# Gate rows of sixteen dense experts: from a selecting matmul to DMA loads from DRAM

## Chip, cores and metric

One Trainium2 chip runs the program on 8 cores. Each core has TensorE, VectorE, ScalarE and GpSimd, and SyncE (SP), which here only issues DMA. The metric is the device time of the slowest core in microseconds. Cores 2b and 2b + 1 both compute the first layers of batch b in full and split its last layers; no data passes between cores.

## The reference

Four blocks, each an attention over a 77-token context and a feed-forward part, with a layer norm ahead of each and a residual behind it. Input x is 4 x 512 x 128, fp32. Only the first feed-forward part is touched:

```python
logits = -dist2 + jnp.einsum('bld,ed->ble', x, rw) + rb
topv, topi = jax.lax.top_k(logits, TOP_K)
w = jax.nn.softmax(topv, axis=-1)
hidden = jax.nn.gelu(jnp.einsum('bld,efd->blef', x, w1) + b1, approximate=False)
exp_out = jnp.einsum('blef,edf->bled', hidden, w2) + b2
sel = jnp.take_along_axis(exp_out, topi[..., None], axis=2)
fused = jnp.sum(w[..., None] * sel, axis=2)
```

There are 16 experts with 512 hidden units, and each token uses 4. The kernel computes all 16 for all 512 tokens of a batch and multiplies each by its gate, which is zero where the expert wasn't chosen.

## The kernel before

The 512 tokens of a batch are two threads of two 128-token tiles. Each stage (X0, F0a, F0, N1, X1, ...) is a generator per engine, and one merged order, `ORDER`, made from weights per step, says which thread's step comes next; all engines follow the same order. Within an engine instructions run strictly in that order, and waits on other engines are semaphore counts found by label (`after(...)`).

F0a is the router. For each thread s VectorE makes the 16 gates of each token (`cw`, L1613), with tokens on the partitions. The gates are needed the other way round, since an expert's output has features on the partitions and tokens along the row: each gate row must stand on all 128 partitions. Before the change this goes as follows. VectorE splits `cw` into three bf16 parts (`c3`, L1620 and L1623), whose sum is the fp32 gate. TensorE transposes them (L745), ScalarE copies them to `c3T` (L1228). For each expert TensorE multiplies with a selector `sel` (L808), which sums the three parts of row e onto all partitions, and VectorE copies the result from PSUM to `cb` (named `gate_rows`, L1657). The selector is made from `pick` at the start, on GpSimd and VectorE.

F0 runs the experts, even ones in thread 0 and odd ones in thread 1, each over all 512 tokens. Every fp32 product is made of three matmuls with operands split in a high and a low part. Per expert:
- TensorE: 12 matmuls of 512 columns for the hidden layer (L771), 12 for the output (L786), and the gate row (L808).
- ScalarE: four gelus (L1244), one high part of the hidden layer (L1253), the high parts of the weights (L1130).
- VectorE: a cast (L1632) and two subtractions (L1634, L1649) for the parts of the hidden layer, 128 x 1024 each, then the gate row's copy (L1657), then output plus bias times gate (L1664, label "gated").
- GpSimd: the low parts of w1 and w2 (L1973), and the sum over experts (L2000, label "added"), all 128 x 512. The last two sums are VectorE's (L1671).

The tiles `cb` and `tmp` have two buffers each, by the expert's parity. VectorE also has two reductions over later weights in this stage (L1872).

SP loads the experts' weights into a ring of four: load n waits until the w2 part of expert n - 4 is made. Ahead of load 4 it waits for the values of X1, writes them to DRAM and reads them back in another layout (`repack`); behind load 8 stands the 2 MB load of later head weights. The changed waits are all in this loop, in `router`, and in `gated`.

After F0 the summed output is transposed back (L564) and added to x, and the norm and the attention X1 follow.

Of the kernel before, what the change touches and what calls it, by code (L numbers as in the profile page):

```python
# [16 lines left out]
F32 = mybir.dt.float32  # L17
# [199 lines left out]
def network(nc, plan, x, small, heads1, heads3F, experts, rows, bias, out):  # L217
    with ExitStack() as ctx:
# [9 lines left out]
        identb = sb("identb", [P, P], BF16)  # L228
# [4 lines left out]
        pick = sb("pick", [P, E0], BF16)  # L233
        sel = sb("sel", [P, E0, P], BF16)
# [78 lines left out]
        c3 = sb("c3", [P, THREADS, T, P], BF16)  # L313
        c3T = sb("c3T", [P, THREADS, HALF], BF16)
# [42 lines left out]
        values_out, values_in = sem("values_out"), sem("values_in")  # L357
        by_rows = nc.dram_tensor("values_by_rows", (H16 * KEYS, D), F32, kind="Internal").ap()
# [13 lines left out]
        def expert_in(n):  # L372

            return w_in[n % RING], 16 * (n // RING + 1)

# [53 lines left out]
        with nc.Block() as block:  # L429
            @block.sync  # L430
            def _(sp):
# [19 lines left out]

                for n in range(EXPERTS_ALL):
                    if n == RING:
                        repack("X1", 1)
# [5 lines left out]
                    sp.dma_start(ring[:, n % RING, :], experts[n]).then_inc(w_in[n % RING], 16)  # L460
                    if n == E0 // 2:
                        for g in range(THREADS):
                            sp.wait_ge(*after("values made", "X1", g))
                        sp.dma_start(hp[:, :], heads3F).then_inc(heads3F_in, 16)
# [7 lines left out]
            def _(pe):  # L472
# [230 lines left out]
                def router(st, s):  # L703
# [37 lines left out]
                    if st == "F0a":  # L741
                        ybb = yb[:, s, :].bitcast(BF16)
                        pe.wait_ge(*after("gate parts", s))
                        for k in range(T):
                            ins = nc.tensor.transpose(ybb[:, k * P:(k + 1) * P], c3[:, s, k, :], identb[:, :])  # L745
                    else:
                        pe.wait_ge(*after("expert probs", s, st))
                        for k in range(T):
                            ins = nc.tensor.transpose(yb[0:E1, s, k * P:(k + 1) * P], pr[:, s * T + k, :], ident[:, :])
# [3 lines left out]
                def experts(st, s):  # L753
# [39 lines left out]
                    for i in range(F0_EACH + 1):  # L793
# [6 lines left out]
                        if i < F0_EACH:  # L800

                            e = i * THREADS + s
                            if i == 0:
                                for p in range(THREADS):
                                    pe.wait_ge(*after("read", p, "y", "F0a", "gates"))
                                pe.wait_ge(*after("sel"))
# [242 lines left out]
            def _(act):  # L1049
# [165 lines left out]
                def router(st, s):  # L1215
# [183 lines left out]
            def _(dve):  # L1399
# [53 lines left out]
                def attention(st, s):  # L1453
# [116 lines left out]
                def router(st, s):  # L1570
# [553 lines left out]
```

## Time and profile before

| | |
|---|---|
| Median of 3 runs | 480.47 us (478.77 to 481.8) |
| Profiled execution, its own time | 482.35 us |
| Its span, slowest core (7) | 480.6 us (all cores 472.9 to 480.6) |
| TensorE busy | 366.4 us (76%) |
| VectorE busy | 347.4 us (72%) |
| ScalarE busy | 208.0 us (43%) |
| GpSimd busy | 175.5 us (37%) |
| Mean granted TensorE clock, die 0 and die 1 | 0.873 and 0.845 |

Busy shares are averages over stages with different limits, so they don't say what bounds one stage. The chain of waits does: it goes back from the last instruction, at each step to what released it. The timeline then shows one stretch, instruction by instruction. PE, DVE, ACT and POOL are TensorE, VectorE, ScalarE and GpSimd.

### The profile page before, as it was taken

The numbers are of one execution on the slowest core, as the hardware profiler recorded it, in microseconds if no ns is written. First come the engines' busy times: TensorE is split into PE (matmuls) and PEld (weight loads), VectorE is DVE, ScalarE is ACT, GpSimd is POOL, SyncE is SP. The second block draws the span as 40 slices with busy tenths as digits, with TensorE's granted clock in tenths as the row PEclk, the third lists the DMA queues.
The fourth block names the chain that finished last, engine by engine and source line by source line (L and its number), as shares of the span: only waits on it lengthen the run. The fifth ranks groups of instructions, "written<-read, shape, count | busy, mean of one in ns | idle before, by whom it ended". The sixth has DMA issues, their size and how long they took to land.

```text
span 480.6 us, 6241 instructions; the slowest of 8 cores (472.9 to 480.6 us)
## 1 busy us (share of the span) xinstructions
PE 366.4 (76%) x1916; PEld 277.4 (58%) x1916; DVE 347.4 (72%) x1265; ACT 208.0 (43%) x526; POOL 175.5 (37%) x139
## 2 busy tenths in 40 slices
PE   5789969999999758888859995143434577889955
PEld 2578846777777534676839983032332244457935
DVE  6893266999999985936985016999999983176462
ACT  1454458777777702422413432233443313464222
POOL 5252302687888741533023200255555520000030
PEclk9999789888889996995778997566677597999999
DMA  8700050153322210000101400000000000000000
GB/s 216 253 1 2 1 175 17 48 215 133 89 88 87 89 44 0 2 0 1 27 28 32 144 1 1 1 0 1 3 1 1 0 1 1 0 1 1 1 1 11
DMA packets 8695, 20.62 MB, mean 43 GB/s; under 512 B 606, under 2 KB 5078, under 8 KB 8407
## 3 DMA queue, kind: packets, MB, share of 16 engines
q1 hardware_dynamic: 8643, 20.23, 13.4%
q8 instruction: 15, 0.25, 0.2%
q14 instruction: 17, 0.14, 0.1%
q10 hardware_dynamic: 20, 0.01, 0.0%
HBM read 19.15 MB, written 1.08 MB: 42 GB/s over the span
## 4 chain that ended last, share of the span: by engine, by line
DVE 45%; PE 41%; issue 8%; ACT 3%; DMA 1%; POOL 1%; SPq 0%; DVEq 0%; ACTq 0%
DVE head_weights L1493 11%; DVE m8b L1488 6%; DVE hidden_low L1649 4%; PE scores L771 4%; PE result L647 4%; PE turned L786 3%; PE result L962 3%; PE scores L938 3%; PE scores L599 2%; DVE gated L1708 2%; DVE probabilities L1511 2%; DVE m L1706 2%; PE scores L972 2%; DVE m8a L1488 2%; DVE mx L1509 2%
## 5 line engine op out<-in xcount | busy, mean ns | idle before, releaser
L1973 POOL TENSOR_TENSOR w_low<-expert_ring,w_high 128x512 fp32r<-128x512 f32 x32 | 56.7, 1790 | 38.1 <-ACT w_high L1130 38.1
L620 PE MATMUL turned<-ident,probabilities 128*128 128x128 f32 (+2 forms) x130 | 23.9, 311 | 58.5 <-POOL probabilities L1947 47.4
L620 PEld LDWEIGHTS turned<-ident,probabilities 128*128 128x128 f32 (+2 forms) x130 | 16.0, 154 | 69.0 <-issue 57.5
L1244 ACT ACTIVATE big<-scores,small_weights 128x512 f32<-128x512 f32 x64 | 42.1, 683 | 26.2 <-PE scores L771 25.6
L1918 POOL TENSOR_TENSOR rstd<-ve,minus_half 128x2 f32<-128x2 f32 (+1 forms) x16 | 10.8, 673 | 114.8 <-DVE ve L1422 114.8
L1168 ACT ACTIVATE big<-turned 128x384 f32<-128x384 f32 (+2 forms) x40 | 20.2, 513 | 46.5 <-PE turned L620 46.5
L647 PE MATMUL result<-values_X_X,big 128*128 128x128 f32 x260 | 39.1, 305 | 1.4 <-ACT big L1168 1.4
L1493 DVE MATCH_REPLACE8 head_weights<-m8b,head_weights 128x77 f32<-128x77 f32 x192 | 40.1, 219 | 0.0
L647 PEld LDWEIGHTS result<-values_X_X,big 128*128 128x128 f32 x260 | 36.6, 219 | 3.9 <-ACT big L1168 3.4
L1962 POOL TENSOR_TENSOR probabilities<-probabilities,rs 128x616 f32<-128x616 f32 (+1 forms) x20 | 22.1, 1112 | 39.2 <-DVE rs L1524 39.2
L1634 DVE TENSOR_TENSOR hidden_low<-big,hidden_high 128x1024 fp32r<-128x1024 f32 x16 | 32.2, 2015 | 0.5
L1649 DVE TENSOR_TENSOR hidden_low<-big,hidden_high 128x1024 fp32r<-128x1024 f32 x16 | 29.5, 1845 | 2.6 <-ACT hidden_high L1253 2.6
L771 PE MATMUL scores<-x_high,w_high 128*128 128x512 f32 x64 | 29.9, 468 | 1.1 <-ACT big L1244 1.1
L786 PE MATMUL turned<-hidden_high,w_high 128*128 128x512 f32 x64 | 26.7, 417 | 4.9 <-DVE gated L1664 4.9
L487 PE MATMUL turned<-onesb 128*128 128x512 bf16 x74 | 24.8, 474 | 5.8 <-DVE gated L1708 3.3
L1488 DVE MAX8 m8b<-head_weights 128x8 f32<-128x77 f32 x192 | 29.0, 219 | 0.0
L1177 ACT ACTIVATE probabilities<-scores,minus_peak 128x77 f32<-128x77 f32 x64 | 14.7, 343 | 31.2 <-DVE minus_peak L1497 31.2
L599 PE MATMUL scores<-keys_X_X,gate_rows 128*128 128x308 f32 x64 | 23.1, 496 | 4.8 <-ACT probabilities L1177 4.1
L2000 POOL TENSOR_TENSOR yT<-yT,gated 128x512 f32<-128x512 f32 x14 | 24.0, 1716 | 7.0 <-DVE gated L1664 6.4
L771 PE MATMUL scores<-x_low,w_high 128*128 128x512 f32 x64 | 26.5, 413 | 0.0
L771 PE MATMUL scores<-x_high,w_low 128*128 128x512 f32 x64 | 26.5, 413 | 0.0
L786 PE MATMUL turned<-hidden_low,w_high 128*128 128x512 f32 x64 | 26.0, 407 | 0.0
(258 smaller groups left out, 923.5 us busy)
## 6 DMA issues: line engine op xcount, KB each, us to landing
expert_ring<-in_experts SPq DMA_DIRECT2D x24, 512.0 KB, 3.6
head_weights<-in_heads SPq DMA_DIRECT2D x1, 2048.0 KB, 14.3
head_weights<-in_heads3F SPq DMA_DIRECT2D x1, 2048.0 KB, 9.4
small_weights<-in_small SPq DMA_DIRECT2D x1, 832.0 KB, 7.9
values_by_rows<-values_X_X SPq DMA_DIRECT2D x1, 616.0 KB
values_X_X<-values_by_rows SPq DMA_DIRECT2D x1, 576.0 KB
values_by_rows<-values_X_X SPq DMA_DIRECT2D x1, 308.0 KB
small_weights<-in_small SPq DMA_DIRECT2D x1, 302.0 KB, 4.4
```

The lines of the kernel that those rows point to most:

```text
L487: nc.tensor.matmul(bank(s, b), onesb[:, :], onesb[:, :].unsqueeze(1).to_broadcast([P, TILES, P]), start=True, stop=True)
L599: ins = nc.tensor.matmul(bank(s, b)[:, 0:4 * KEYS], query[:, s, k * P:(k + 1) * P], K[st][:, c:c + 4 * KEYS], start=True, stop=True)
L620: ins = nc.tensor.transpose(tb[0:rows, s, (c - c0) * P:(c - c0 + 1) * P], probs[:, s, u // 2, c * P:c * P + rows], ident[:, :])
L647: ins = nc.tensor.matmul(yb[:, s, tile * P:(tile + 1) * P], turned_tile(s, tile)[0:rows, c, :], values_of(st)[0:rows, c * D:(c + 1) * D], ...
L771: ins = nc.tensor.matmul(sc[:, s, f % 2, :], w, m, start=(n == 0), stop=(n == 2))
L786: ins = nc.tensor.matmul(tb[:, s, :], w, m, start=(f == n == 0), stop=(f == FT - 1 and n == 2))
L1244: nc.scalar.activation(big[:, s, (slot_ + f) * SEQ:(slot_ + f + 1) * SEQ], sc[:, s, f % 2, :], ACT.Gelu, bias=bias1(e, f)).then_inc(*a.tic ...
L1488: nc.vector.max(m8[:, s, h, :], src).then_inc(*v.tick())
L1493: nc.vector.match_replace(work, m8[:, s, h, :], src, TAKEN).then_inc(*v.tick())
L1634: nc.vector.tensor_tensor(low, src, exact(high), ALU.subtract).then_inc(*v.tick(*label))
L1649: nc.vector.tensor_tensor(hl[:, p, own], src, exact(hh[:, p, own]), ALU.subtract)\
L1973: nc.gpsimd.tensor_tensor(low[:, n % 2, :], raw(n, part), exact(high[:, n % 2, :]), ALU.subtract)\
```

## The change

The three bf16 parts, the bf16 transposes, the selector and all that makes it, the 16 gate-row matmuls and the 16 copies from PSUM are gone. Instead TensorE transposes the fp32 gates (two transposes per thread), ScalarE copies them to `gates_by_expert` (16 partitions x 512), SP writes that tile to a DRAM scratch, and for each expert loads its row of 2 KB onto all 128 partitions of `cb`. The first two rows are loaded right after the write, the others behind the weight load of expert e + 4. The X1 repack now stands behind the first two rows, ahead of load 6 and no longer ahead of load 4.

```diff
+                def gate_row_load(e):
+                    if e >= THREADS:
+                        sp.wait_ge(*after("gated", e - THREADS))
+                    sp.dma_start(cb[:, e % THREADS, :], gate_rows_dram[e:e + 1, :].to_broadcast([P, SEQ]))\
+                        .then_inc(row_in[e % THREADS], 16)
                 for n in range(EXPERTS_ALL):
-                    if n == RING:
+                    if n == RING + THREADS:
+                        for s in range(THREADS):
+                            half = slice(s * HALF, (s + 1) * HALF)
+                            sp.wait_ge(*after("gates by expert", s))
+                            sp.dma_start(gate_rows_dram[:, half], gates_by_expert[:, half]).then_inc(gates_out, 16)
+                        sp.wait_ge(gates_out, 16 * THREADS)
+                        for e in range(THREADS):
+                            gate_row_load(e)
                         repack("X1", 1)
...
                     sp.dma_start(ring[:, n % RING, :], experts[n]).then_inc(w_in[n % RING], 16)
+                    if RING + THREADS <= n < E0 + RING:
+                        gate_row_load(n - RING)
...
-                    if st == "F0a":
-                        ybb = yb[:, s, :].bitcast(BF16)
-                        pe.wait_ge(*after("gate parts", s))
-                        for k in range(T):
-                            ins = nc.tensor.transpose(ybb[:, k * P:(k + 1) * P], c3[:, s, k, :], identb[:, :])
...
+                    pe.wait_ge(*after("expert probs", s, st))
+                    for k in range(T):
+                        gates = cw[:, s, k, :] if st == "F0a" else pr[:, s * T + k, :]
+                        ins = nc.tensor.transpose(yb[0:n, s, k * P:(k + 1) * P], gates, ident[:, :])
...
-                            claim(s, "y", st, "row", e)
-                            nc.tensor.matmul(yb[:, s, :], sel[:, e, :], c3T[:, :, :].rearrange("p s q -> p (s q)"),
-                                             start=True, stop=True).then_inc(*t.tick("gate row in", e))
...
-                        nc.scalar.activation(c3T[:, s, :], yb[:, s, :].bitcast(BF16)[:, 0:HALF], ACT.Copy)\
-                            .then_inc(*a.tick())
+                        nc.scalar.activation(gates_by_expert[:, s * HALF:(s + 1) * HALF], yb[0:E0, s, 0:HALF],
+                                             ACT.Copy).then_inc(*a.tick("gates by expert", s))
...
-                        dve.wait_ge(*after("pick"))
-                        nc.vector.tensor_copy(sel[:, :, :], pick[:, :].unsqueeze(2).to_broadcast([P, E0, P]))\
-                            .then_inc(*v.tick("sel"))
...
-                        for k in range(3):
-                            part = c3[:, s, :, k * E0:(k + 1) * E0]
-                            dve.wait_ge(*v.now())
-                            nc.vector.tensor_copy(part, cw[:, s, :, :]).then_inc(*v.tick("gate parts", s))
-                            if k < 2:
-                                dve.wait_ge(*v.now())
-                                nc.vector.tensor_tensor(cw[:, s, :, :], cw[:, s, :, :], part, ALU.subtract)\
-                                    .then_inc(*v.tick())
...
-                        dve.wait_ge(*after("gate row in", e))
-                        nc.vector.tensor_copy(cb[:, p, :], yb[:, p, :]).then_inc(*v.tick())
-                        read(p, "y", st, "row", e)
+                        dve.wait_ge(*gate_row(e))
                         dve.wait_ge(*after("expert out", e))
```

At the start also go: the memsets of `c3` and `c3T` on VectorE, and on GpSimd the memsets of `identb` and `pick`, three selects for `pick` and one for `identb`.

## Rows read from the trace of the kernel before

**Rows 1.** Chain of waits, 60 to 185 us: shares by line.

```profile
by line: issue 21.9%; DVE hidden_low L1649 17.1%; PE scores L771 16.4%; PE turned L786 11.7%; DVE gate_rows L1657 5.9%; DVE hidden_high L1632 5.0%; DVE hidden_low L1634 2.5%; ACT big L1244 2.2%; PE scores L599 1.9%; DVE gated L1664 1.7%; DV
```

**Rows 2.** Timeline, one steady expert: start us, us, engine, line, operation, out<-in, shapes, count.

```profile
127.17 0.68 DVE L1632 CAST hidden_high<-big 128x1024 fp32r<-128x1024 f32 x1
127.33 1.67 POOL L2000 TENSOR_TENSOR yT<-yT,gated 128x512 f32<-128x512 f32 x1 [0.42 <-DVE gated L1664]
127.89 2.19 DVE L1634 TENSOR_TENSOR hidden_low<-big,hidden_high 128x1024 fp32r<-128x1024 f32 x1
128.96 4.49 POOL L1973 TENSOR_TENSOR w_low<-expert_ring,w_high 128x512 fp32r<-128x512 f32 x2
130.01 2.30 DVE L1649 TENSOR_TENSOR hidden_low<-big,hidden_high 128x1024 fp32r<-128x1024 f32 x1
132.23 0.68 DVE L1657 COPY gate_rows<-result 128x512 f32<-128x512 f32 x1
133.04 0.75 DVE L1664 SCALAR_TENSOR_TENSOR gated<-turned,small_weights,gate_rows 128x512 f32<-128x512 f32 x1
133.71 0.68 DVE L1632 CAST hidden_high<-big 128x1024 fp32r<-128x1024 f32 x1
```

**Rows 3.** Timeline: one VectorE and one GpSimd operation, the other engine not in the way.

```profile
73.44 1.23 DVE L1649 TENSOR_TENSOR hidden_low<-big,hidden_high 128x1024 fp32r<-128x1024 f32 x1 [0.95 <-ACT hidden_high L1253]
...
79.72 1.28 POOL L1973 TENSOR_TENSOR w_low<-expert_ring,w_high 128x512 fp32r<-128x512 f32 x1 [3.90 <-ACT w_high L1130]
```

**Rows 4.** Timeline, VectorE: first and thirteenth gate product, and the two reductions.

```profile
85.61 0.75 DVE L1664 SCALAR_TENSOR_TENSOR gated<-turned,small_weights,gate_rows 128x512 f32<-128x512 f32 x1
...
109.66 1.26 DVE L1872 TENSOR_REDUCE qsum<-small_weights 128x1 f32<-128x512 f32 x2
...
165.79 0.75 DVE L1664 SCALAR_TENSOR_TENSOR gated<-turned,small_weights,gate_rows 128x512 f32<-128x512 f32 x1
```

**Rows 5.** Timeline of TensorE, and busy times by engine; last three: granted clock, DMA share, GB/s.

```profile
104.88 0.43 PE L771 MATMUL scores<-x_high,w_high 128*128 128x512 f32 x1
...
111.46 0.43 PE L771 MATMUL scores<-x_high,w_high 128*128 128x512 f32 x1
...
123.62 0.39 PE L771 MATMUL scores<-x_high,w_high 128*128 128x512 f32 x1
...
124.53 0.39 PE L771 MATMUL scores<-x_low,w_high 128*128 128x512 f32 x1
...
107.00:110.00 3.00, 3.00 (x13) 2.51 (x12) 2.97 (x3) 2.91 (x5) 1.56 (x1) 0.81 0.94 395
```

**Rows 6.** Timeline: end of the router stage.

```profile
61.07 0.18 DVE L1620 CAST c<-cw 128x32 bf16<-128x32 f32 x1
...
62.13 0.27 DVE L1625 MEMSET yT<- 128x256 f32 x1
...
66.61 0.43 DVE L1634 TENSOR_TENSOR x_low<-xnT,x_high 128x256 fp32r<-128x256 f32 x1
...
67.18 0.76 PE L771 MATMUL scores<-x_high,w_high 128*128 128x512 f32 x1
```

**Rows 7.** Timeline: the last experts.

```profile
168.26 2.25 POOL L1973 TENSOR_TENSOR w_low<-expert_ring,w_high 128x512 fp32r<-128x512 f32 x1
...
170.78 1.22 DVE L1649 TENSOR_TENSOR hidden_low<-big,hidden_high 128x1024 fp32r<-128x1024 f32 x1
...
175.87 0.69 DVE L1671 TENSOR_TENSOR yT<-yT,gated 128x512 f32<-128x512 f32 x1
```

**Rows 8.** DMA issues (count, KB each, median us to landing), and SP's waits.

```profile
expert_ring<-in_experts SPq DMA_DIRECT2D x24, 512.0 KB, 3.6
head_weights<-in_heads SPq DMA_DIRECT2D x1, 2048.0 KB, 14.3
...
SPq L447 <- DMA values_by_rows<-values_X_X: 7.7, 2, 4.5
```

**Rows 9.** Timeline, VectorE at the start: the operation behind the selector's copy.

```profile
14.24 0.80 DVE L1509 TENSOR_REDUCE mx<-scores 128x8 f32<-128x616 f32 x1 [0.17 <-PE scores L599]
```

More of the change, by code:

```diff
@@ L227, in network @@
         ident = sb("ident", [P, P])
-        identb = sb("identb", [P, P], BF16)
         ones = sb("ones", [P, P])
@@ L232, in network @@
         headmask = sb("headmask", [P, H16])
-        pick = sb("pick", [P, E0], BF16)
-        sel = sb("sel", [P, E0, P], BF16)
         onesb = sb("onesb", [P, P], BF16)
@@ L312, in network @@
         cw = sb("cw", [P, THREADS, T, E0])
-        c3 = sb("c3", [P, THREADS, T, P], BF16)
-        c3T = sb("c3T", [P, THREADS, HALF], BF16)
+        gates_by_expert = sb("gates_by_expert", [E0, SEQ])
         dn = sb("dn", [P, THREADS, 2, T])
@@ L357, in network @@
         values_out, values_in = sem("values_out"), sem("values_in")
+        gates_out = sem("gates_out")
+        row_in = [sem(f"gate_row_in{p}") for p in range(THREADS)]
+        gate_rows_dram = nc.dram_tensor("gates_by_row", (E0, SEQ), F32, kind="Internal").ap()
         by_rows = nc.dram_tensor("values_by_rows", (H16 * KEYS, D), F32, kind="Internal").ap()
@@ L374, in expert_in, with gate_row @@
             return w_in[n % RING], 16 * (n // RING + 1)
+        def gate_row(e):
+            return row_in[e % THREADS], 16 * (e // THREADS + 1)
         def raw(n, part):
@@ L740, in router @@
                     keep_busy(s, "y", "gates " + st)
-                    if st == "F0a":
-                        ybb = yb[:, s, :].bitcast(BF16)
-                        pe.wait_ge(*after("gate parts", s))
-                        for k in range(T):
-                            ins = nc.tensor.transpose(ybb[:, k * P:(k + 1) * P], c3[:, s, k, :], identb[:, :])
[L746 to L749, printed above, removed]
+                    pe.wait_ge(*after("expert probs", s, st))
+                    for k in range(T):
+                        gates = cw[:, s, k, :] if st == "F0a" else pr[:, s * T + k, :]
+                        ins = nc.tensor.transpose(yb[0:n, s, k * P:(k + 1) * P], gates, ident[:, :])
                     ins.then_inc(*t.tick("gates turned", s, st))
@@ L799, in experts @@
                             hidden(i + 1, 1)
[L800 to L806, printed above, removed]
-                            claim(s, "y", st, "row", e)
-                            nc.tensor.matmul(yb[:, s, :], sel[:, e, :], c3T[:, :, :].rearrange("p s q -> p (s q)"),
-                                             start=True, stop=True).then_inc(*t.tick("gate row in", e))
                         yield
@@ L1662, in gated @@
                             dve.wait_ge(*after("added", e - THREADS))
-                        dve.wait_ge(*v.now())
                         nc.vector.scalar_tensor_tensor(tmp[:, p, :], tb[:, p, :], bias2(e), cb[:, p, :],
@@ L1849, in _ @@
                 nc.vector.memset(minus_half[:, :], -0.5).then_inc(*v.tick("minus half"))
-                nc.vector.memset(c3[:, :, :, :], 0.0).then_inc(*v.tick())
-                nc.vector.memset(c3T[:, :, :], 0.0).then_inc(*v.tick())
                 for m in (top, lg):
@@ L2031, in _ @@
                 nc.gpsimd.memset(ident[:, :], 0.0).then_inc(*g.tick())
-                nc.gpsimd.memset(identb[:, :], 0.0).then_inc(*g.tick())
-                nc.gpsimd.memset(pick[:, :], 0.0).then_inc(*g.tick())
                 nc.gpsimd.memset(onesb[:, :], 1.0).then_inc(*g.tick())
@@ L2042, in _ @@
                                         base=7, pattern=[[8, H16]], channel_multiplier=-1).then_inc(*g.tick("headmask"))
-                for k in range(3):
-                    nc.gpsimd.affine_select(out=pick[:, :], in_=pick[:, :], compare_op=ALU.not_equal, fill=1.0,
-                                            base=-E0 * k, pattern=[[-1, E0]], channel_multiplier=1)\
-                        .then_inc(*g.tick("pick"))
-                    pool.wait_ge(*g.now())
-                for m in (ident, identb):
-                    nc.gpsimd.affine_select(out=m[:, :], in_=m[:, :], compare_op=ALU.not_equal, fill=1.0, base=0,
-                                            pattern=[[-1, P]], channel_multiplier=1).then_inc(*g.tick("ident"))
+                nc.gpsimd.affine_select(out=ident[:, :], in_=ident[:, :], compare_op=ALU.not_equal, fill=1.0, base=0,
+                                        pattern=[[-1, P]], channel_multiplier=1).then_inc(*g.tick("ident"))
                 nc.gpsimd.affine_select(out=upto[:, :], in_=upto[:, :], compare_op=ALU.is_ge, fill=0.0, base=0,
```

## The prediction

> **What bounds the kernel now.** I read the chain of waits first, cut to the stage of the dense experts (60 to 185 us): its largest shares are issue, the VectorE line L1649, the TensorE lines of the two products, and L1657, the copy of the gate row that the change removes [rows 1]. So VectorE is on the path, and the removed line is on it.
>
> Then the timeline of one steady expert, VectorE and GpSimd together [rows 2]. The expert runs from the cast at 127.17 to the next cast at 133.71: 6.54 us. VectorE has no gap in it: cast 0.68, two subtractions of 2.19 and 2.30, gate copy 0.68, product with the gate 0.75. But a subtraction of the same size took 1.23 us where GpSimd was idle, and one of GpSimd's 1.28 us where VectorE did nothing that slows it [rows 3]. In the steady expert they take turns: GpSimd's sum starts at 127.33, and the cast must first end at 127.85. The subtraction issued at 127.89 ends at 130.08, one GpSimd and one VectorE duration later. GpSimd's pair ends at 133.45, which is 1.14 after the second subtraction's end at 132.31: its last operation ran wholly behind it, beside the copy and the product, both of which read PSUM. One resource is thus handed between the two engines from 127.17 to 133.45, 6.28 us of every 6.54, and is free for only 0.26.
>
> Last TensorE [rows 5]. From 104.88 to 111.46 it issued 25 matmuls (24 and the gate row) in 6.58 us while its clock, at the upper of its levels, was granted at 0.81. So 24 cost 6.58 x 24 / 25 = 6.32. At the full grant four take 124.53 - 123.62 = 0.91, so 24 take 5.46.
>
> **The change, part by part.** The sum is made against the profiled execution's 482.35 us (span 480.6 and 1.75 around it). The median of the runs is 480.47. I subtract the same gain from both.
>
> *Router stage.* Per thread VectorE loses three casts and two subtractions, from 61.07 to the memset at 62.13, which is 1.06 us [rows 6]. The second thread's five are the same. Both lie in a stretch with VectorE busy back to back up to the split of x, whose end at 66.61 + 0.43 = 67.04 releases the first product at 67.18. 2 x 1.06 = **2.1**. The transposes turn from two bf16 into two fp32 of 16 columns on the stationary side, with the two fillers behind them. They were at most 0.97 (66.21 to 67.18) and I leave that length alone. If only the first thread's operations were covered by its logits the gain is 1.0: bounds 1.0 and 2.2. ScalarE's copy to the new tile is as large per partition as the old one: nothing.
>
> *Steady experts.* Each loses the copy (0.68) on VectorE and one matmul of 0.26 on TensorE. By VectorE alone the period would be 6.54 - 0.68 = 5.86; by TensorE 5.46 to 6.32; by the shared turns it can't be below 6.28, for the three GpSimd operations, the cast and the two subtractions are all still there. The copy's 0.68 was time in which GpSimd ran undisturbed. Without it the next cast meets GpSimd's last operation and waits: that is what is late next. I take 6.28, which the throttled TensorE nearly equals. From the first gate product to the thirteenth, 85.61 to 165.79, there are 80.2 us for 12 periods, one of them with the two reductions of 1.26 in it [rows 4]. After: 12 x 6.28 = 75.4, and of the reductions all but the 0.4 of slack that VectorE then has (6.28 - 5.86), 0.9: 76.3, with 0.3 for hand-overs 76.6. Gain **3.6**. Bounds: 12 x 5.86 + 1.3 = 71.6 (gain 8.6) and nothing.
> The Trainium skill, in SBUF — State Buffer (Who interferes with whom), has it that a VectorE operation with two SBUF inputs and a GpSimd operation that reads SBUF hold the shared pair for the whole instruction, one after the other. Taken with whole recorded durations (0.68 + 2 x 1.23 + 3 x 1.28 = 6.98) that would forbid the 6.54 that the trace shows, so some of GpSimd's recorded duration lies outside its turn; by the rule taken so, the stage would gain nothing, the third case below.
>
> *Tail.* The last three copies are on the chain (0.68 each). Without the first, the subtraction at 170.78 comes to about 170.1 and meets GpSimd's operation, which runs to 168.26 + 2.25 = 170.51 [rows 7]: 0.4 is given back. The first sum on VectorE then waits for GpSimd's last one, about 172.9, and three operations follow (0.69 + 0.75 + 0.69, with gaps 2.3): 175.1 against 176.56. Gain **1.4**, bounds 0.7 and 2.2.
>
> *DMA.* Added: two writes of 16 KB, and 16 loads of 256 KB. The nearest row is the expert's 512 KB at 3.6 us; the far bound is the 14.3 of the 2 MB load [rows 8]. On SP's queue a row load stands behind the expert load for e + 4 and waits for the product of e - 2. Row 9 as example: the product of expert 7 is the one at 133.04, and the w2 part of expert 9 is done with GpSimd's pair at 133.45 [rows 2]. SP issues then, so 3.6 + 3.6 and half a microsecond of issue land it at about 141, and its product comes two periods after that of expert 7, near 145.6. Margin 4.5. The first rows: gates at about 65, a write (as the repack's, whose two waits were 7.7 in all), then two loads, all before 76; needed at about 83 (85.61 less 2.1). The repack is moved behind them, to about 70 to 76, and its result is first used behind the experts, after 170. Expert loads 4 and 5 are issued earlier, load 6 waits as before for the w2 part of expert 2, made after the first gate product. Queued behind the new waits on SP are only expert loads, used a period or more later. All this costs nothing while the margin stands.
> By DMA: Bandwidth & Descriptors (Anatomy of one DMA) of the Trainium skill a row load would be an estimated 2.6 us (2.0 fixed and 0.26 MB at 436 GB/s), and the margin 1 us larger.
>
> *Start.* Gone: the selector's copy on VectorE, two memsets, four GpSimd selects. The next VectorE operation waits 0.17 for TensorE's scores with the copy still there [rows 9], so nothing is gained. TensorE's first fillers begin some 1 us earlier and then wait for weights: nothing.
>
> Sum: 2.1 + 3.6 + 1.4 = 7.1. 482.35 - 7.1 = 475.25 for the profiled execution, 480.47 - 7.1 = **473.4** for the median.
>
> **The rivals.**
> 1. *VectorE's copy is saved whole*, since turns are rearranged or overlap: 2.1 + 8.6 + 2.0 = 12.7, 467.8. For: VectorE is back to back [rows 2]. Against: the free 0.26, and TensorE's 6.32.
> 2. *The period becomes TensorE's or is not shortened at all*: the denser matmuls are granted less, or the turns fill whatever is left (6.4 to 6.54 a period). 2.1 + 0 to 1.7 + 1.0 gives 3.1 to 4.8, 476.5. For: 6.32 is already above 6.28 and the slowest of 8 cores is timed. Against: the full pace near 124 [rows 5].
> 3. *Late gate rows, slower than before.* VectorE waits in order at each gate product, and behind it stand the cast and subtraction that TensorE waits for. The loop is: product of e - 2, SP, expert load, row load, product of e. It sets the period once it exceeds two periods, 12.6 us, and makes the kernel slower once over 2 x 6.54 + 2 x 3.5 / 12 = 13.7, since 3.5 is saved in the router stage and tail. If a row landed in 14.3 instead of 3.6, the loop would be 18 and the period 9: 12 x 2.5 = 30, less 3.5, 507. Against: 3.6 for twice the bytes. For: 128 reads of one 2 KB row on each of 8 cores is a pattern that the trace doesn't hold.
> 4. *Given back later*: the following stages start at another point of TensorE's clock grant. At most some us either way; it widens the range by 2.
>
> **The numbers.** Forecast 0.50, rival 1 0.15, rival 2 0.26, rival 3 0.05, rival 4 alone 0.04. A change under 1% (4.8 us) can't be told from none here. The forecast's own range is 5 to 9.5 gained, nearly all over 4.8: 0.47. Rival 1: 0.15. Rival 2 is mostly below: 0.06 above. Rival 4: half within. Faster 0.69, same 0.25, slower 0.06. The range from 467.5 (rival 1's value) to 477.8 (rival 2 with its smaller gain) leaves out rival 3 and the outer edges, under 0.2.
>
> **What would show it.** Right: steady periods of 6.25 to 6.35 between gate products, cast or subtractions that grow (the cast from 0.68 to about 1.1), GpSimd with almost no idle time in 100 to 160, and no wait of VectorE on a DMA. First product of the stage near 65. Rival 1: periods of 5.9. Rival 2: TensorE without idle at a grant near 0.81. Rival 3: VectorE's gate products waiting for the gate-row load. The prediction is wrong if the cast stays at 0.68 and GpSimd idles, or if periods stay at 6.54.

## The result and the profile after

The changed kernel takes 477.1 us in the median of 15 runs, the kernel before 482.0 in as many beside it. The ratio is 0.989, with a 95% interval of 0.986 to 0.993: about 5.2 us or 1.1% faster, where 7.1 had been forecast. The ratio leaves out one run of the changed kernel, of 492.1 us, in which one die ran at a lower clock. The profiled execution took 475.51 us with a span of 473.8.

Spans and granted clocks of the cores, from the view of the cores after the change:

```profile
core 0: 466.6 us, clock 0.868
...
core 2: 473.8 us, clock 0.856
...
die 0 (median of its cores): 469.7 us, clock 0.862
die 1 (median of its cores): 470.6 us, clock 0.862
```

The slowest core is core 2 now and was core 7 before, so I compare all eight cores. From each core's VectorE timeline I took four times: the first gate product, the thirteenth, the end of the last sum over the experts, and the span. Means over the 8 cores, of two profiles of each of the two kernels (the second pair are e10 and e11 below):

| stretch | before | before again | after | after again |
|---|---|---|---|---|
| to the first gate product | 83.3 | 82.5 | 79.3 | 80.6 |
| first to thirteenth product | 79.1 | 79.5 | 75.1 | 75.5 |
| thirteenth product to last sum | 11.1 | 10.9 | 11.7 | 12.1 |
| behind the experts | 302.1 | 301.2 | 304.0 | 301.9 |
| span | 475.6 | 474.1 | 470.1 | 470.2 |

The gain lies in the first two rows; the last two of the four stretches give some back. Below, "the stretch" is the second row and "the tail" the third. The chain of waits from 60 to 170 us after, shares by line, answers to [rows 1]:

```profile
by line: POOL w_low L1958 34.6%; POOL yT L1985 15.3%; PE scores L784 13.9%; DMA expert_ring<-in_experts 9.0%; PE turned L799 7.7%; DMA gate_rows<-gates_by_row 4.6%; issue 3.0%; ACT big L1247 2.9%; ACT w_high L1133 2.1%; ACT hidden_high L125
```

VectorE has gone from the top of the chain and GpSimd stands there with half of it. Two DMA lines have come in: a load of expert weights, and the new row load. One steady expert of the changed kernel, the timeline of VectorE (start, duration, line, operation), to be laid beside [rows 2]:

```profile
121.88 2.31 DVE L1639 TENSOR_TENSOR hidden_low<-big,hidden_high 128x1024 fp32r<-128x1024 f32 x1
124.12 0.74 DVE L1651 SCALAR_TENSOR_TENSOR gated<-turned,small_weights,gate_rows 128x512 f32<-128x512 f32 x1
124.78 1.12 DVE L1622 CAST hidden_high<-big 128x1024 fp32r<-128x1024 f32 x1
125.93 2.20 DVE L1624 TENSOR_TENSOR hidden_low<-big,hidden_high 128x1024 fp32r<-128x1024 f32 x1
128.06 2.33 DVE L1639 TENSOR_TENSOR hidden_low<-big,hidden_high 128x1024 fp32r<-128x1024 f32 x1
130.31 0.74 DVE L1651 SCALAR_TENSOR_TENSOR gated<-turned,small_weights,gate_rows 128x512 f32<-128x512 f32 x1
```

and GpSimd's of the same stretch:

```profile
123.07 3.98 POOL L1958 TENSOR_TENSOR w_low<-expert_ring,w_high 128x512 fp32r<-128x512 f32 x2
127.19 2.11 POOL L1985 TENSOR_TENSOR yT<-yT,gated 128x512 f32<-128x512 f32 x1
129.25 4.00 POOL L1958 TENSOR_TENSOR w_low<-expert_ring,w_high 128x512 fp32r<-128x512 f32 x2
```

From product to product it is 6.19 us. The copy is gone, and the cast has grown from 0.68 to 1.12. GpSimd has almost no idle time left: 0.14 between the pair and the sum, and none elsewhere, since on the page the operation behind the sum begins 0.05 before the sum ends.

The three waits of VectorE on a row, in the same timeline:

```profile
111.64 0.75 DVE L1651 SCALAR_TENSOR_TENSOR gated<-turned,small_weights,gate_rows 128x512 f32<-128x512 f32 x1 [1.00 <-DMA gate_rows<-gates_by_row]
...
162.18 0.75 DVE L1651 SCALAR_TENSOR_TENSOR gated<-turned,small_weights,gate_rows 128x512 f32<-128x512 f32 x1 [0.90 <-DMA gate_rows<-gates_by_row]
...
165.66 0.75 DVE L1651 SCALAR_TENSOR_TENSOR gated<-turned,small_weights,gate_rows 128x512 f32<-128x512 f32 x1 [1.94 <-DMA gate_rows<-gates_by_row]
```

They are the products of experts 5, 14 and 15. SP's issues of the last two rows, GpSimd's last weight part and the product of expert 13, in order of time:

```profile
156.30 0.33 SPq L476 DMA_DIRECT2D expert_ring<-in_experts  x1
156.68 0.43 SPq L458 DMA_DIRECT2D gate_rows<-gates_by_row  x1
...
158.73 1.47 POOL L1958 TENSOR_TENSOR w_low<-expert_ring,w_high 128x512 fp32r<-128x512 f32 x1 [0.75 <-ACT w_high L1133]
158.99 0.74 DVE L1651 SCALAR_TENSOR_TENSOR gated<-turned,small_weights,gate_rows 128x512 f32<-128x512 f32 x1
...
160.22 0.33 SPq L476 DMA_DIRECT2D expert_ring<-in_experts  x1
160.60 0.43 SPq L458 DMA_DIRECT2D gate_rows<-gates_by_row  x1
```

The DMA view (count, KB each, median us to landing):

```profile
expert_ring<-in_experts SPq DMA_DIRECT2D x24, 512.0 KB, 4.9
gate_rows<-gates_by_row SPq DMA_DIRECT2D x16, 256.0 KB, 5.3
head_weights<-in_heads SPq DMA_DIRECT2D x1, 2048.0 KB, 14.5
head_weights<-in_heads3F SPq DMA_DIRECT2D x1, 2048.0 KB, 13.9
```

The product of expert 13 has freed row 15's buffer at 159.73, but SP issues row 15 only at 160.60: it stands behind a weight load, and that one waits for GpSimd's last weight part, which ends at 160.20. The row landed 5.0 us after its issue. All eight cores have such a wait in the tail, 1.3 to 2.8 us in sum on each.

### The profile page after: what moved, and what is told of

It is laid out like the page before. It is cut to its first block, busy times and chain, and to the rows that moved or that the text cites. A ratio compares the mean times of both kernels' runs of the same rounds, so it can differ in the third digit from the quotient of the medians.

```text
span 473.8 us, 6184 instructions; the slowest of 8 cores (466.6 to 473.8 us)
## 1 busy us (share of the span) xinstructions
PE 364.8 (77%) x1900; PEld 274.2 (58%) x1900; DVE 339.2 (72%) x1236; ACT 208.0 (44%) x526; POOL 179.9 (38%) x133
## 4 chain that ended last, share of the span: by engine, by line
PE 39%; DVE 37%; POOL 13%; DMA 4%; ACT 4%; issue 3%; SPq 0%; POOLq 0%; DVEq 0%; ACTq 0%
DVE head_weights L1492 11%; POOL w_low L1958 8%; DVE m8b L1487 6%; PE result L665 4%; POOL yT L1985 4%; PE scores L784 3%; PE result L965 3%; PE scores L941 3%; PE scores L617 2%; DVE gated L1695 2%; DVE probabilities L1510 2%; DMA expert_ring<-in_experts 2%; DVE m L1693 2%; PE scores L975 2%; DVE m8a L1487 2%
## 5 line engine op out<-in xcount | busy, mean ns | idle before, releaser
L1639 DVE TENSOR_TENSOR hidden_low<-big,hidden_high 128x1024 fp32r<-128x1024 f32 x16 | 32.0, 2000 | 2.2 <-ACT hidden_high L1256 2.2
L1624 DVE TENSOR_TENSOR hidden_low<-big,hidden_high 128x1024 fp32r<-128x1024 f32 x16 | 32.3, 2020 | 0.5
L784 PE MATMUL scores<-x_high,w_high 128*128 128x512 f32 x64 | 27.3, 426 | 3.3 <-POOL w_low L1958 1.4
L1985 POOL TENSOR_TENSOR yT<-yT,gated 128x512 f32<-128x512 f32 x14 | 28.8, 2058 | 2.0
L784 PE MATMUL scores<-x_low,w_high 128*128 128x512 f32 x64 | 25.3, 395 | 0.0
L784 PE MATMUL scores<-x_high,w_low 128*128 128x512 f32 x64 | 25.3, 395 | 0.0
L799 PE MATMUL turned<-hidden_high,w_low 128*128 128x512 f32 x64 | 25.1, 392 | 0.0
```

The lines of the kernel that those rows point to most:

```text
L784: ins = nc.tensor.matmul(sc[:, s, f % 2, :], w, m, start=(n == 0), stop=(n == 2))
L799: ins = nc.tensor.matmul(tb[:, s, :], w, m, start=(f == n == 0), stop=(f == FT - 1 and n == 2))
L1624: nc.vector.tensor_tensor(low, src, exact(high), ALU.subtract).then_inc(*v.tick(*label))
L1639: nc.vector.tensor_tensor(hl[:, p, own], src, exact(hh[:, p, own]), ALU.subtract)\
L1985: nc.gpsimd.tensor_tensor(total, total, tmp[:, 1 - s, :], ALU.add)\
```

## The experiments

A turn is the time in which one of the two engines holds a resource that the other must then wait for. Theory after the result: (1) the steady period is the sum of six turns that VectorE and GpSimd take on one resource; (2) the tail is lost to late gate rows; (3) the router's five operations are worth 2.2. Rivals: the period is TensorE's or VectorE's own; the row load is slow because of what it reads; the time behind the experts is part of the effect. Numbers of stretches below are means over the 8 cores of one profile, as in the table.

**e1, the copy back.**

```diff
+                        dve.wait_ge(*after("gates turned", p, "F0a"))
+                        nc.vector.tensor_copy(spare[:, p, :], yb[:, p, :]).then_inc(*v.tick())
                         dve.wait_ge(*gate_row(e))
                         dve.wait_ge(*after("expert out", e))
+                        dve.wait_ge(*v.now())
```

> The changed kernel, with a copy of 128x512 from PSUM to a spare tile put back ahead of each gate product on VectorE (its result is read by nothing). Gate rows still come by DMA. Theory (the two engines take turns on one resource, six turns per expert; without the copy GpSimd is never idle, with it VectorE is back to back): the steady period goes from 6.19 back to about 6.55, so the stage from first to thirteenth gate product grows from 75.1 to about 79, the cast falls from 1.12 to 0.68 and GpSimd idles about 0.9 per expert again. Total about 4 us above the changed kernel, some 481. Rival (the period of 6.19 comes from TensorE's one matmul less, or from the DMA rows being there early): the copy changes nothing, 6.19 stays, total 477.

Measured: 482.48 us beside 480.49, ratio 1.004 (1.001 to 1.007). The stretch to the thirteenth product is 80.5. VectorE and then GpSimd, the same columns as above:

```profile
123.68 0.68 DVE L1648 COPY spare<-result 128x512 f32<-128x512 f32 x1
124.56 0.75 DVE L1655 SCALAR_TENSOR_TENSOR gated<-turned,small_weights,gate_rows 128x512 f32<-128x512 f32 x1 [0.20 <-PE scores L785]
125.23 0.68 DVE L1623 CAST hidden_high<-big 128x1024 fp32r<-128x1024 f32 x1
...
130.30 0.68 DVE L1648 COPY spare<-result 128x512 f32<-128x512 f32 x1
```

```profile
118.76 1.68 POOL L1989 TENSOR_TENSOR yT<-yT,gated 128x512 f32<-128x512 f32 x1 [0.49 <-DVE gated L1655]
120.41 4.50 POOL L1962 TENSOR_TENSOR w_low<-expert_ring,w_high 128x512 fp32r<-128x512 f32 x2
125.39 1.68 POOL L1989 TENSOR_TENSOR yT<-yT,gated 128x512 f32<-128x512 f32 x1 [0.48 <-DVE gated L1655]
```

The period is 6.62, the cast is 0.68 again and GpSimd waits for the product again. It is 0.08 longer than in the kernel before, and the stretch 1.5 longer than expected: the product starts 0.20 after the copy's end here and 0.13 after it in [rows 2]. With the copy VectorE's order sets the period, without it the turns do; DMA rows and the missing matmul give no steady gain of their own.

**e2, one turn nearly taken away.**

```diff
-                            nc.gpsimd.tensor_tensor(total, total, tmp[:, 1 - s, :], ALU.add)\
+                            nc.gpsimd.tensor_tensor(total[:, 0:8], total[:, 0:8], tmp[:, 1 - s, 0:8], ALU.add)\
```

The edit adds 8 columns instead of 512 of each operand, so the output lacks the rest of the sum.

> The changed kernel, with GpSimd's sum over experts done on 8 of 1024 columns only (the output leaves the rest out), so one of the six turns per expert is nearly gone. Theory of turns: the period falls by about one GpSimd operation, 1.1 us, to 5.1, and TensorE's 5.46 becomes the bound: 5.5 to 5.7 per expert, stage about 67 to 69 instead of 75. Rival (VectorE's own operations bound the stage, GpSimd only shares bandwidth and is not the bound): VectorE's subtractions still last 2.2, and the period stays within 0.2 of 6.19.

Measured in one run: 471.1 us, the stretch 67.6, so 5.6 per expert. VectorE:

```profile
124.23 0.93 DVE L1622 CAST hidden_high<-big 128x1024 fp32r<-128x1024 f32 x1 [0.65 <-PE turned L799]
125.19 2.20 DVE L1624 TENSOR_TENSOR hidden_low<-big,hidden_high 128x1024 fp32r<-128x1024 f32 x1
127.31 1.22 DVE L1639 TENSOR_TENSOR hidden_low<-big,hidden_high 128x1024 fp32r<-128x1024 f32 x1
128.45 0.74 DVE L1651 SCALAR_TENSOR_TENSOR gated<-turned,small_weights,gate_rows 128x512 f32<-128x512 f32 x1
129.52 1.08 DVE L1622 CAST hidden_high<-big 128x1024 fp32r<-128x1024 f32 x1 [0.33 <-PE turned L799]
```

One subtraction is back at 1.22 and the other still lasts 2.20, a whole GpSimd turn longer. VectorE now waits for TensorE, the next bound: its 24 matmuls take 5.46 at the full grant by [rows 5]. No operation of VectorE was touched, so its own work was not what set 6.19. The granted clock was 1.00 from 105 to 150 us on all eight cores, so the throttled TensorE, which could have stood beside the turns, didn't decide either.

**e3, the row ahead of the weights.** In SP's loop the two lines of the row load stand ahead of the ring's wait and load instead of behind them.

> The changed kernel, with SP issuing gate row e ahead of the weight load for expert e + 4 instead of behind it. Theory (the last rows are late because each stands behind a 512 KB load and behind that load's wait): VectorE's waits on the gate rows, 1.3 to 2.8 us per core in the tail and up to 1.0 in the middle, nearly vanish, the tail from thirteenth product to the last sum goes from 11.7 to about 9.7, total 2 us below the changed kernel, some 475. Rival (two row buffers are the limit: a row waits for the product two before it, and that wait is what is late): waits of over 1 us stay, total 477.

Measured: ratio 0.989 (0.986 to 0.992), the stretch 76.0 and the tail 11.3. A miss for my theory, which had said 9.7 for the tail. The order does what it can: row 15 is issued 0.03 after the product of expert 13 ends, and no longer 0.87, on all cores. That takes the waits on rows in the tail from 2.2 and 2.7 (means of the two profiles of the changed kernel) to 1.7. But every core still has a wait of 0.5 to 2.4 on the last row, since the product of expert 13 frees the buffer too late for a landing of 3.9 to 5.8. And the other order costs something, for weight load 9 now comes later behind the 2 MB load. From the view of ScalarE's waits on core 4, 90 to 160 us:

```profile
ACT w_high L1133 <- DMA expert_ring<-in_experts: 3.0, 1, 3.0
```

**e4, the copy on ScalarE, no DMA rows.** The kernel before, with the copy from PSUM as a ScalarE activation at the end of its step, ahead of which it waits for the row's matmul and the product two before:

```diff
+                            act.wait_ge(*after("gate row in", e))
+                            if e >= THREADS:
+                                act.wait_ge(*after("gated", e - THREADS))
+                            nc.scalar.activation(cb[:, s, :], yb[:, s, :], ACT.Copy).then_inc(*a.tick("gate row out", e))
```

> The kernel before, with the gate row's copy from PSUM done by ScalarE instead of VectorE; matmul with the selector, bf16 parts and SP's order as before, no gate row by DMA. Theory: the steady gain is the copy leaving VectorE and nothing else, so the period is about 6.2 to 6.3, the stage 75 to 76 and, with no late rows, the tail 9.7 instead of 11.1, while the router keeps its 2.2: total some 5 us below the kernel before, about 477, level with the changed kernel. Rival (ScalarE or the row matmul in the bank is late next): period 6.5 and 482.

Measured: 475.21 beside 480.49, ratio 0.988 (0.985 to 0.991). The stretch is 75.25, all cores within 0.1. The same steady gain thus comes without a byte of DMA, and the whole time is not above that of the changed kernel (ratio 0.989). The tail is 10.75, not 9.7: the last product waits 1.04 for ScalarE's copy of its row.

**e5, four row buffers.**

```diff
-                    if e >= THREADS:
-                        sp.wait_ge(*after("gated", e - THREADS))
+                    if e >= RING:
+                        sp.wait_ge(*after("gated", e - RING))
...
-                        for e in range(THREADS):
+                        for e in range(RING):
...
-                    if RING + THREADS <= n < E0 + RING:
-                        gate_row_load(n - RING)
+                    if RING + THREADS <= n < E0 + THREADS:
+                        gate_row_load(n - THREADS)
```

> The changed kernel with four gate-row buffers in a tile of their own: rows 0 to 3 are loaded right after the write, row e + 2 behind the weight load for expert e + 4, so a row is asked for two periods earlier. Theory (a row takes 4 to 6 us from issue to landing and the changed kernel leaves the last rows less than that): no wait of VectorE on a gate row anywhere, the tail from thirteenth product to the last sum falls from 11.7 to about 9.7, the stage keeps its 75; total some 2 us below the changed kernel, 475. Rival (the row loads crowd out the weight loads whenever they come): ScalarE waits for an expert's weights behind the 2 MB load, 1 to 3 us, the stage grows to 76 to 77 and the total stays at 477.

Measured: 474.46 beside 480.35, ratio 0.988 (0.987 to 0.990). The stretch is 75.0 and the tail 9.88, within 0.04 on all cores. The end of the tail:

```profile
164.99 0.69 DVE L1659 TENSOR_TENSOR yT<-yT,gated 128x512 f32<-128x512 f32 x1 [0.53 <-POOL yT L1986]
165.88 0.75 DVE L1652 SCALAR_TENSOR_TENSOR gated<-turned,small_weights,rows 128x512 f32<-128x512 f32 x1 [0.20 <-PE turned L800]
```

No core waits for a row. The tail that I had predicted is there once the rows are. In the total the intervals of this kernel and of the changed one (0.986 to 0.993) overlap, so the 2 us that I expected are seen in the tail and not in the time.

**e6, the cast on ScalarE,** on top of e5: ScalarE writes the first half of the high part as it does the second, behind its wait for the output of the expert two before.

> The kernel with four gate-row buffers, and the cast of the first half of the hidden layer moved from VectorE to ScalarE, so five turns per expert are left. Theory of turns: 6.19 less the cast's turn of about 0.7 gives 5.5, TensorE's 24 matmuls need 5.46 at the full grant, so 5.5 to 5.8 per expert, the stage 67 to 70, total some 469. Rival (ScalarE becomes the bound: 4.5 busy per 6 now, and 1.1 more, in a strict order with waits on TensorE): period 6.0 to 6.5, total 474 to 478.

Measured: 484.49, ratio 1.008 (1.005 to 1.012), slower. ScalarE, then VectorE:

```profile
123.54 1.06 ACT L1266 ACTIVATE hidden_high<-big 128x1024 fp32r<-128x1024 f32 x1 [1.14 <-PE turned L800]
...
130.22 1.06 ACT L1266 ACTIVATE hidden_high<-big 128x1024 fp32r<-128x1024 f32 x1 [1.11 <-PE turned L800]
```

```profile
124.74 1.23 DVE L1649 TENSOR_TENSOR hidden_low<-big,hidden_high 128x1024 fp32r<-128x1024 f32 x1 [1.15 <-ACT hidden_high L1266]
127.56 2.06 DVE L1653 TENSOR_TENSOR hidden_low<-big,hidden_high 128x1024 fp32r<-128x1024 f32 x1 [1.60 <-ACT hidden_high L1257]
```

The period is 6.68, a miss: I had expected 5.5 to 5.8, and even the rival no more than 6.5. ScalarE waits at the cast for TensorE's output, and the gelus and weight parts behind it wait too, so VectorE waits twice for ScalarE. A turn fewer gave nothing here: the operation had come behind a wait on another engine, and the sum of the turns was no longer what bound. This run therefore says nothing for or against the turns.

**e7, other data for the rows.**

```diff
-                    sp.dma_start(cb[:, e % THREADS, :], gate_rows_dram[e:e + 1, :].to_broadcast([P, SEQ]))\
+                    sp.dma_start(cb[:, e % THREADS, :], experts[e][:, 0:SEQ])\
```

> The changed kernel with each gate-row load reading 128 different pieces of 2 KB from the weights of expert e instead of 128 times the same 2 KB row (the gates are therefore replaced by weights, the output is not the reference's). Same bytes, same issues, same waits. Theory A (reading one row 128 times, on 8 cores, is what makes the load slow): time to landing falls from 5.3 to about 3.5, waits on rows in the tail nearly vanish. Theory B (the load is slow because it stands behind 512 KB and moves in 2 KB pieces): landing stays 5 to 5.5, waits of 1 to 3 us stay.

Measured in one run: 478.01 us. The waits in the tail stay, 1.2 to 3.1 on every core, and the tail is 11.6. The median to landing was 3.8, but e5, with the one repeated row, had 4.0 on its slowest core, so that number doesn't separate the two. Reading one row 128 times is not what makes the last rows late. For row 5, beside the 2 MB load, it stays open: no core waited for it here, and it landed in 5.3 to 8.5, against 7.7 to 10.9 in the two profiles of the changed kernel, but 6.4 to 9.7 in e8, which reads the repeated row.

**e8, the router's operations back,** three casts, two subtractions and a copy of one element per thread, on spare tiles.

> The changed kernel with three casts, two subtractions and one copy of a single element put back per thread in the router, into spare tiles, ahead of the transposes. Theory (these lie back to back on the chain): from the first logits operation to the last split of x 7.7 us again instead of 5.54, the first product of the stage 2.2 later, total 2 above the changed kernel. Rival (they only fill time that the second thread's logits or TensorE's fillers take anyway): under 1.

Measured in one run: 480.73 us. From the first logits operation to the start of the last split of x it is 58.57 to 66.66, 8.09 with six operations per thread, against 5.54 after and 7.72 before, the same on all cores within 0.02 in both. The router's term holds. The time to the first product is 83.4, against 79.3 and 80.6 in the two profiles of the changed kernel, but these two differ by 1.3 themselves, so the number that counts is the one of the stretch inside the router.

**e9, all sums on VectorE,** on top of e5: GpSimd's sum goes, and VectorE's, which both kernels have for the last two experts, is done for all.

> The kernel with four gate-row buffers, and the sum over experts moved from GpSimd to VectorE for every expert, as both kernels already do for the last two. GpSimd's turn of 1.1 to 1.2 us is replaced by a VectorE operation of 0.69. Theory of turns: the period is the six turns' sum, so it goes from 6.19 to about 5.75; VectorE alone would need 0.74 + 0.69 + 0.69 + 2 x 1.2 = 4.5, TensorE 5.5. Stage 69 to 70 instead of 75, total about 5 us below the four-buffer kernel: 469 to 470. Rival (VectorE's own busy time is what bounds the stage, so work given to it makes it longer): 6.19 + 0.69 = 6.9, the stage 82, total 482.

Measured: 473.21 beside 482.87, ratio 0.981 (0.975 to 0.987). On core 0, VectorE:

```profile
122.81 1.78 DVE L1623 CAST hidden_high<-big 128x1024 fp32r<-128x1024 f32 x1
124.62 1.22 DVE L1625 TENSOR_TENSOR hidden_low<-big,hidden_high 128x1024 fp32r<-128x1024 f32 x1
125.77 1.22 DVE L1640 TENSOR_TENSOR hidden_low<-big,hidden_high 128x1024 fp32r<-128x1024 f32 x1
126.90 0.74 DVE L1649 SCALAR_TENSOR_TENSOR gated<-turned,small_weights,rows 128x512 f32<-128x512 f32 x1
127.68 1.00 DVE L1653 TENSOR_TENSOR yT<-yT,gated 128x512 f32<-128x512 f32 x1
128.61 1.79 DVE L1623 CAST hidden_high<-big 128x1024 fp32r<-128x1024 f32 x1
```

The period is 5.80: VectorE was given more work and the stage became shorter. From two periods the length of a GpSimd turn can be estimated, if VectorE's operations hold the resource for their own durations (0.68, twice 1.22, and 0.69 for the sum). The changed kernel gives (6.19 - 3.12) / 3 = 1.02 and this one (5.80 - 3.81) / 2 = 1.00, and in e2 the two subtractions differ by 2.20 - 1.22 = 0.98. The three agree, and all are below the 1.28 of [rows 3].

The mean stretch was only 72.1, where 69 to 70 was expected, since it runs from 70.8 to 75.9 over the cores. The 75.9 is core 3, where ScalarE waited 3.5 for an expert's weights, behind the 2 MB load.

**e10 and e11, the two kernels again.**

> The changed kernel once more, unaltered. The question is the time behind the experts (last sum to the end), which was 304.0 us in the mean of the cores with the change and 302.1 before it. Theory A (the change gives 2 us back there): 303.5 to 304.5 again. Theory B (which level of the later stages a core falls on varies from run to run): anything from 302 to 304.

> The kernel before once more, unaltered, for the same question. Theory A: 302.1 again within 0.5. Theory B: 301.5 to 304, with cores at 299 and at 306.

Measured: 476.54 and 479.51, with 301.9 and 301.2 us behind the experts. Single cores lie from 299.3 to 304.6 and from 297.5 to 304.9. The 304.0 of the first profile didn't come again, so theory A in its size falls. A smaller loss may be there: over e1 to e9 and e12 the means are 301.7 to 304.1, 303.1 on average, against the 302.1 and 301.2 of the two profiles of the kernel before. Most of the spread is one stretch that takes 52.9 or 56.2 us: from the choice of the own half's queries to the end of the first norm statistics of the last attention's result. In the first pair of profiles 4 cores took the short and 4 the long time before, 2 and 6 after, with no instruction of it changed.

**e12, the 2 MB load at the end,** on top of e9:

```diff
-                    if n == E0 // 2:
+                    if n == E0 + RING - 1:
```

> The kernel with four gate-row buffers and all sums on VectorE, and the 2 MB load of later head weights moved from behind weight load 8 to behind weight load 19, the last of this stage. Theory (with shorter periods ScalarE waits up to 3.5 us for one expert's weights behind the 2 MB on the same queue): no such wait, the stage from first to thirteenth gate product is 70.8 on every core instead of 70.8 to 75.9, the total 1 to 2 us below the kernel without this edit, ratio to the kernel before about 0.977. Rival (the head weights are then late for the stage of the chosen experts): a wait of TensorE there of 1 us or more, and no gain.

Measured: 470.7 beside 480.69, ratio 0.977 (0.971 to 0.984), the lowest of the study, though its interval overlaps that of e9. The stretch is 71.9 to 72.0 on all eight cores. The waits for weights are gone and so is the spread, as expected, though not at 70.8: the turns fall in another order here, with the first cast at 0.68 and the second subtraction at 2.3, in a period of 5.81. In that order the tail is shorter, 9.4 against the 10.3 of the cores that took 70.8 in e9 (two cores of e9 have the new order too, 71.9 and 9.4). Stretch and tail together are 81.4 against 81.1, so nearly all of the 1.1 is only moved.

## Why the prediction was right, and where it was not

The total lies in the range and on the forecast's side, 5.2 gained against 7.1. The range itself was written a little wider than its ends give: rival 1 is 467.8, not 467.5, and rival 2 with a gain of 3.1 is 477.4, not 477.8; 477.1 is inside both. Step by step:

- **What bounds the kernel.** Right. [rows 2 and 3] had shown the turns; e1 put cover back, e2 took one away and e9 replaced one by a shorter one, and the period followed. After the result the rule of the Trainium skill, SBUF — State Buffer (Who interferes with whom), can be held to numbers. The exclusion holds: from 80 to 155 us one subtraction lasts 1.21 (on core 6 two, 1.21 and 1.23) and all others 2.20 to 2.33, on all eight cores, none in between. (That section of the Trainium skill says "for the whole instruction" of VectorE's two-port modes, and separately that an operation with two SBUF inputs contends with a GpSimd one that reads SBUF; the prediction ran the two together.) But whole recorded durations can't be added up: that gave 6.98 a period and no gain, and the measured 6.19 says that part of a recorded duration lies outside the turn. By the estimate in e9 it is about 0.3 of GpSimd's 1.28. What remained open in the prediction, how much of it, was taken from the trace and came out 0.09 too long.
- **Router, 2.1.** 2.18 on every core.
- **Steady experts, 3.6.** 4.0 in both pairs of profiles. Part of this agreement is luck. I started from core 7's 80.2, where the mean is 79.1 and 79.5, and came to 76.6, where it is 75.1 and 75.5: both ends were about 1 too high. The floor was wrong in detail: I had it at 6.28, and the period is 6.19. That part of the 6.28 were hand-overs which a waiting operation doesn't need is argued only. Rival 1, VectorE alone at 5.86, did not come, and rival 2 neither: the granted clock is 1.00 from 80 to 155 us on all eight cores of the changed kernel, and the period got shorter. Rival 3 came in small, below. Of the signs that I had named for the forecast two did not hold: the period is under the 6.25 to 6.35, and VectorE does wait on a DMA.
- **The first products.** Not in my sum. From the first cast to the first gate product it is 14.3 instead of 15.1 in the mean, 0.8 more gained. There the missing copy counts before the turns bind, and hardly the matmul: with the copy back and no matmul (e1) it is 15.2, with the matmul and no copy on VectorE (e4) 14.4.
- **Tail, gain 1.4.** The step that failed: 0.6 and 1.2 lost in the two pairs. The mechanism on VectorE was right, since e5 has 9.9 against 11.0 before, a gain of 1.1. But my margin for the rows was worked out for a steady period and applied to the tail. In the steady stage the two products that use one buffer are 12.4 apart. At the end it is 165.66 - 158.99 = 6.7, from expert 13 to expert 15, with the wait in it. The product itself (0.74), the 0.87 to the issue behind another load and the landing of 5.0 fill these 6.7, and 1.9 of them are VectorE's wait. The failed sentence is "all this costs nothing while the margin stands".
- **DMA in the middle.** Row 5 was late as well, by up to 1.0 and 1.8 in the two profiles, on the cores that show it. It stands on the same queue as the 2 MB load, and its landing took 10.2 (issue at 101.46, product at 111.64). I had the 14.3 us row in [rows 8] and used it for a rival only. The estimate of 2.6 from DMA: Bandwidth & Descriptors in the Trainium skill (Anatomy of one DMA) rests on a fit to DMAs that GpSimd issues, while these are SP's; no landing below 3.2 was seen in the changed kernel.
- **Behind the experts.** 1.9 and 0.7 lost in the two pairs, which is where rival 4 had put a loss. Not explained: the cores' levels vary from profile to profile of the same kernel by more than that, and whether the change shifts them is open.

Together for the first pair: to the first product 4.0 (2.2 router, 0.9 behind it, and the rest, 0.9, from stages that nothing has touched), stretch 4.0, tail -0.6, behind -1.9, in all 5.5. For the second pair: 1.9 (2.2 router, 0.7 behind it, and -1.0 from the untouched stages), stretch 4.0, tail -1.2, behind -0.7, in all 4.0. The untouched stages thus vary by about 1 either way; router and stretch are the same in both.

## What to carry to other kernels

Where two engines slow each other, add up the shared operations of both and treat the sum as one engine; removing an operation that isn't part of it helps only until that sum binds, and moving one from the slower to the faster partner can help although the receiving engine looked full (e9). It does not when the operation then stands behind a wait on another engine (e6). When a value comes by DMA instead of from an engine, work out its lead time at the first use, beside the largest load on the queue, and at the last uses, not only in the steady state: depth in buffers made the last rows timely, and the order on the queue only shortened the wait.

## What was not expected of the hardware

- VectorE at 99% busy (74.6 of the 75 us from 80 to 155, core 0 of the changed kernel) was not VectorE at its limit: its recorded durations hold the waits for its turn. In e9 it had 0.69 more work per expert and the period fell from 6.19 to 5.80.
- Denser TensorE work brought no lower grant. From 80 to 155 us the granted clock was 1.00 on all eight cores after and after again, and 0.95 or more in e9. It was lower in the kernel before, 0.85 to 0.89 on cores 4 to 7, and 1.00 everywhere in the same kernel again. With the lower grant TensorE was busy for 73.6 to 75.0 of these 75 us, and the stretch was 77.4 to 80.2 on those four cores, against 79.5 to 79.6 on the twelve at full grant (both profiles of the kernel before). So a TensorE almost without idle time did not lengthen the stretch by more than 0.7.
- On two of these cores, 4 and 5, the stretch was some 2 shorter, with the copy in place and a period of 6.30. VectorE and GpSimd of core 4, to be laid beside [rows 2]:

```profile
121.42 1.53 DVE L1632 CAST hidden_high<-big 128x1024 fp32r<-128x1024 f32 x1
122.98 2.20 DVE L1634 TENSOR_TENSOR hidden_low<-big,hidden_high 128x1024 fp32r<-128x1024 f32 x1
125.10 1.21 DVE L1649 TENSOR_TENSOR hidden_low<-big,hidden_high 128x1024 fp32r<-128x1024 f32 x1
125.65 3.04 POOL L1973 TENSOR_TENSOR w_low<-expert_ring,w_high 128x512 fp32r<-128x512 f32 x2 [1.56 <-ACT w_high L1130]
```

  One subtraction is at 1.21 and the cast at 1.53: GpSimd stood idle for 1.56 ahead of its pair, waiting for ScalarE, and so more of its turns fell beside the copy and the product, which [rows 2] shows it can pass. The work is that of [rows 2] and only the phase between the engines differs. "With the copy VectorE's order sets the period" therefore holds for the phase of the other cores; that the slower TensorE made the shift is argued, not shown.
- A 256 KB row load took 5.3 us in the median from issue to landing, longer than the 4.9 of the 512 KB loads on the same queue. It is so on all eight cores in both profiles of the changed kernel: 3.9 to 5.9 for the rows, 3.6 to 4.9 for the weights.
